# Attention ahead of a mixture of experts: query spreading in one round, V behind the first scores, fewer dummy matmuls

### Which function is being tuned?

```python
x = x + tanh(g_xattn) * xattn(layernorm(x), ctx, ctx, mask)      # 16 heads of 8, 128 queries, 128 keys
x = x + tanh(g_ffn) * moe(layernorm(x))                          # 8 experts, top 2 by sigmoid gate, and a shared one
# xattn: q = LN(x) Wq.T; k, v = ctx Wk.T, ctx Wv.T
#        softmax(where(mask, q.k / sqrt(8), -1e9)) @ v, heads joined, @ Wo.T
# moe:   sum_e w_e * (gelu(h Wu_e.T + bu_e) Wd_e.T + bd_e) + 0.1 * shared(h),  h: 256 tokens x 128, F = 512
```

### What does the change do?

The queries of both sequences are spread in one round into banks 0 to 3, beside the keys in 4 to 7; the banks of the later stages are renumbered accordingly. The projection of V moves from ahead of the query spreading to behind the first four units' scores. The scores of units 4 to 7 are formed as three and one, the turned scores of units 0 to 2 go into a block with the last of them, the second turn of the maxima goes ahead of the block of units 4 to 6, and one value product goes behind the first turn of the outputs. Of the five dummies between V and the scores one is left, and of twelve dummies behind attention six. GpSimd computes the second norm's inverse deviations after five weights in place of seven.

```diff
-    SPLIT_FIRST = 7
+    SPLIT_FIRST = 5
...
-        SCORE_BANK = (0, 1, 2, 3, 7, 0, 1, 2)
-        EXP_BANK = (4, 5, 6, 7, 3, 0, 1, 4)
-        PV_FIRST = [512 * 5 + P * u for u in range(4)] + [512 * 6 + P * j for j in range(3)] + [512 * 2]
+        SCORE_BANK = (4, 5, 6, 7, 3, 4, 5, 6)
+        EXP_BANK = (0, 1, 2, 3, 7, 4, 5, 0)
+        PV_FIRST = [512 * 1 + P * u for u in range(4)] + [512 * 2 + P * j for j in range(3)] + [512 * 6]
...
@@ ScalarE
             high_q(0)
+            high_q(1)
             act_e.wait_ge(s_ks, 1)
-            a.activation(k_parts[:, HALVES[0], :], spread_psum(HALVES[0], TOK), ACT.Copy).then_inc(s_kp_act, 1)
-            high_q(1)
+            a.activation(k_parts[:, HALVES[0], :], spread_psum(K_SPREAD, HALVES[0], slice(0, TOK)), ACT.Copy).then_inc(s_kp_act, 1)
             keep_q_half(0)
-            act_e.wait_ge(s_v, 1)
-            act_e.wait_ge(s_ones, 1)
-            a.activation(values[:, :, :, 0:DH], v_psum.rearrange("p (b h d) -> p b h d", b=NB, h=HEADS), ACT.Copy).then_inc(s_vc, 1)
             keep_q_half(1)
...
+            act_e.wait_ge(s_v, 1)
+            act_e.wait_ge(s_ones, 1)
+            a.activation(values[:, :, :, 0:DH], v_psum.rearrange("p (b h d) -> p b h d", b=NB, h=HEADS), ACT.Copy).then_inc(s_vc, 1)
             act_e.wait_ge(s_row, 16)
...
@@ VectorE
-            low_k()
             keep_xnT(0)
             keep_xnT(1)
+            low_k()
             low_q(0)
+            low_q(1)
             keep_k_half()
-            low_q(1)
             keep_q_half(0)
             keep_q_half(1)
-            for u in range(STRIPS + 1):
+            for u in range(STRIPS + 2):
                 maxima(u)
             low_maxT(0)
-            for u in range(STRIPS + 1, UNITS):
-                maxima(u)
+            maxima(6)
+            maxima(7)
...
@@ TensorE
-            def spread_q(b):
-
-                if b:
-                    pe.wait_ge(s_qp_act, b)
-                    pe.wait_ge(s_qp_dve, b)
-                else:
-                    pe.wait_ge(s_kp_act, 1)
-                    pe.wait_ge(s_kp_dve, 1)
-                pe.wait_ge(s_ql, b + 1)
+            def spread_q():
+
+                pe.wait_ge(s_ql, NB)
                 for g in range(GROUPS):
-                    mm(bank(SPREAD_BANK + g, 0, P), spread[strip(g), Q_HIGH, :], q_high[strip(g), seq(b)], start=True, stop=False)
+                    mm(bank(Q_SPREAD + g, 0, TOK), spread[strip(g), Q_HIGH, :], q_high[strip(g), :], start=True, stop=False)
...
             spread_k()
-            pe.wait_ge(s_wvo, 16)
-            for b in range(NB):
-                last = mm(v_psum[:, seq(b)], ctxT[:, seq(b)], wv, start=True, stop=True)
-            last.then_inc(s_v, 1)
-            keep_clock(2, into=2)
-            spread_q(0)
-            keep_clock(3, into=2)
+            keep_clock(1, into=3)
+            spread_q()
...
-            spread_q(1)
-            pe.wait_ge(s_vc, 1)
-            for u in range(4):
-                mask_scores(u)
+            pe.wait_ge(s_kp_act, 1)
+            mask_scores(0)
+            mask_scores(1)
+            pe.wait_ge(s_kp_dve, 1)
+            mask_scores(2)
+            mask_scores(3)
+            pe.wait_ge(s_qp_act, 1)
+            pe.wait_ge(s_qp_dve, 1)
+            block(score=range(4))
             pe.wait_ge(s_qp_act, NB)
             pe.wait_ge(s_qp_dve, NB)
-            scores(range(4))
+            project_v()
+            pe.wait_ge(s_mx, 1)
+            mask_scores(5)
             for u in range(3):
                 mask_scoresT(u)
-            shifted_scoresT((0, 1, 2), (), ())
+            pe.wait_ge(s_mx, 2)
+            mask_scores(6)
+            pe.wait_ge(s_vc, 1)
             mask_scores(4)
-            for u in (5, 6, 7):
-                pe.wait_ge(s_mx, u - 4)
-                mask_scores(u)
-            scores(range(4, 8))
+            block(score=(4, 5, 6))
+            pe.wait_ge(s_mx, 3)
+            mask_scores(7)
             turn_maxima(0)
+            block(score=(7,), turned=(0, 1, 2))
             pe.wait_ge(s_mx, 5)
             mask_scoresT(3)
-            shifted_scoresT((3,), (0, 1, 2), (0, 1, 2))
-            for u in (4, 5, 6):
+            block(turned=(3,), shift=(0, 1, 2), complete=(0, 1, 2))
+            mask_scoresT(4)
+            for u in (5, 6):
                 pe.wait_ge(s_mx, u + 1)
                 mask_scoresT(u)
-            shifted_scoresT((4, 5, 6), (3,), (3,))
             turn_maxima(1)
+            block(turned=(4, 5, 6), shift=(3,), complete=(3,))
             pe.wait_ge(s_ex, 1)
             mask_scoresT(7)
-            pv(0)
-            shifted_scoresT((7,), (4, 5, 6), (4, 5, 6))
-            shifted_scoresT((), (7,), (7,))
-            for u in range(1, 7):
+            block(turned=(7,), shift=(4, 5, 6), complete=(4, 5, 6))
+            block(shift=(7,), complete=(7,))
+            for u in range(6):
                 pv(u)
             turn_o(0)
+            pv(6)
             pv(7)
             turn_o(1)
             transpose_o(0)
             turn_o(2)
-            keep_clock(1, into=7)
             project_o(0)
-            keep_clock(1, into=7)
             transpose_o(1)
-            keep_clock(1, into=7)
             project_o(1)
-            keep_clock(6, into=7)
+            keep_clock(6, into=3)
             transpose_f(0)
-            keep_clock(2, into=7)
             transpose_f(1)
             pe.wait_ge(s_small, 16)
             gate(0)
-            keep_clock(1, into=6)
             gate(1)
```

More of the change, by code:

```diff
@@ L118, in build, with spread_psum @@
         k_psum, v_psum = bank(2, 0, TOK), bank(3, 0, TOK)
-        SPREAD_BANK = 4
+        K_SPREAD, Q_SPREAD = 4, 0
         HALVES = (slice(0, GROUPS // 2), slice(GROUPS // 2, GROUPS))
-        def spread_psum(groups, size):
-            first, count = SPREAD_BANK + groups.start, groups.stop - groups.start
-            return psum[:, 512 * first:512 * (first + count)].rearrange("p (g t) -> p g t", g=count)[:, :, 0:size]
-        SCORE_BANK = (0, 1, 2, 3, 7, 0, 1, 2)
-        EXP_BANK = (4, 5, 6, 7, 3, 0, 1, 4)
-        PV_FIRST = [512 * 5 + P * u for u in range(4)] + [512 * 6 + P * j for j in range(3)] + [512 * 2]
+        def spread_psum(first, groups, columns):
+            first, count = first + groups.start, groups.stop - groups.start
+            return psum[:, 512 * first:512 * (first + count)].rearrange("p (g t) -> p g t", g=count)[:, :, columns]
+        SCORE_BANK = (4, 5, 6, 7, 3, 4, 5, 6)
+        EXP_BANK = (0, 1, 2, 3, 7, 4, 5, 0)
+        PV_FIRST = [512 * 1 + P * u for u in range(4)] + [512 * 2 + P * j for j in range(3)] + [512 * 6]
         o_psum = [psum[:, first:first + P] for first in PV_FIRST]
         O_PIECES = ((0, (0, 1, 2, 3)), (1, (4, 5, 6)), (1, (7,)))
-        maxT_psum = [bank(b, 0, P) for b in (3, 2)]
-        oT_psum, wo_psum = [bank(b, 0, P) for b in (3, 5)], [bank(b, P, D) for b in (3, 5)]
-        xn2T_psum = [bank(b, 0, P) for b in (3, 5)]
+        maxT_psum = [bank(b, 0, P) for b in (7, 6)]
+        oT_psum, wo_psum = [bank(b, 0, P) for b in (7, 1)], [bank(b, P, D) for b in (7, 1)]
+        xn2T_psum = [bank(b, 0, P) for b in (7, 1)]
         gate_psum = [bank(n, 0, E) for n in (4, 7)]
@@ L238, in ones_for_maxima @@
                 pool.wait_ge(s_strip, 1)
+                pool.wait_ge(s_xn, NB)
                 halves = ident_strip[:, 0:2 * GROUPS].rearrange("p (h g) -> p h g", h=2)
@@ L286, in keep_q_half @@
             def keep_q_half(b):
-                act_e.wait_ge(s_qs, b + 1)
-                a.activation(q_parts[:, HALVES[0], seq(b)], spread_psum(HALVES[0], P), ACT.Copy).then_inc(s_qp_act, 1)
+                act_e.wait_ge(s_qs, 1)
+                a.activation(q_parts[:, HALVES[0], seq(b)], spread_psum(Q_SPREAD, HALVES[0], seq(b)), ACT.Copy).then_inc(s_qp_act, 1)
             act_e.wait_ge(s_k, 1)
@@ L404, in keep_k_half @@
                 dve.wait_ge(s_ks, 1)
-                v.tensor_copy(k_parts[:, HALVES[1], :], spread_psum(HALVES[1], TOK)).then_inc(s_kp_dve, 1)
+                v.tensor_copy(k_parts[:, HALVES[1], :], spread_psum(K_SPREAD, HALVES[1], slice(0, TOK))).then_inc(s_kp_dve, 1)
             def low_q(b):
@@ L411, in keep_q_half @@
             def keep_q_half(b):
-                dve.wait_ge(s_qs, b + 1)
-                v.tensor_copy(q_parts[:, HALVES[1], seq(b)], spread_psum(HALVES[1], P)).then_inc(s_qp_dve, 1)
+                dve.wait_ge(s_qs, 1)
+                v.tensor_copy(q_parts[:, HALVES[1], seq(b)], spread_psum(Q_SPREAD, HALVES[1], seq(b))).then_inc(s_qp_dve, 1)
             def maxima(u):
@@ L628, in spread_k, with project_v @@
                 for g in range(GROUPS):
-                    mm(bank(SPREAD_BANK + g, 0, TOK), spread[strip(g), K_HIGH, :], k_high[strip(g), :], start=True, stop=False)
+                    mm(bank(K_SPREAD + g, 0, TOK), spread[strip(g), K_HIGH, :], k_high[strip(g), :], start=True, stop=False)
                 for g in range(GROUPS):
```

(39 more changed lines are left out.)

### What does the profiler show before the change?

How to read it: one execution, slowest core, us unless ns; L and a number is a source line. 1 busy time by engine, 2 the same in 40 slices (tenths; PEclk the granted TensorE clock), 3 DMA queues, 4 the chain that set the end, 5 groups by cost and what they waited for, 6 DMA issues and landing times.

```text
span 63.1 us, 1383 instructions; the slowest of 8 cores (61.8 to 63.1 us)
## 1 busy us (share of the span) xinstructions
PE 57.4 (91%) x525; PEld 44.1 (70%) x525; DVE 30.8 (49%) x96; ACT 25.7 (41%) x62; POOL 34.4 (55%) x41
## 2 busy tenths in 40 slices
PE   2999858999979899999999999999999999999950
PEld 1335435455644596553498999999999999999930
DVE  1997861329687404777620599843030303060440
ACT  0802060420019469355319727272727271818000
POOL 4957100049699999935179993099999800000000
DMA  0579189999999972000000000000000000000011
GB/s 0 145 157 33 52 209 286 364 309 345 319 369 378 388 326 81 12 0 0 0 0 0 0 0 10 0 0 0 5 0 0 0 0 10 0 0 0 0 42 42
DMA packets 2758, 6.12 MB, mean 97 GB/s; under 512 B 560, under 2 KB 1456, under 8 KB 2752
## 3 DMA queue, kind: packets, MB, share of 16 engines
q1 hardware_dynamic: 2432, 5.86, 27.6%
q0 software_dynamic: 32, 0.04, 4.2%
q10 hardware_dynamic: 288, 0.15, 0.9%
HBM read 5.91 MB, written 0.13 MB: 96 GB/s over the span
## 4 chain that ended last, share of the span: by engine, by line
PE 76%; DMA 13%; DVE 4%; SPq 1%; issue 1%; ACT 1%
PE psum L809 26%; DMA wvo<-wvo_in 13%; PE psum L797 6%; PE psum L798 6%; PE psum L799 6%; PE psum L694 5%; PE psum L610 4%; PE psum L708 3%; PE psum L669 3%; PE psum L681 3%; PE psum L718 2%; PE psum L676 2%; PE psum L728 2%; PE psum L700 1%; DVE maxT L430 1%; PE psum L662 1%
## 5 line engine op out<-in xcount | busy, mean ns | idle before, releaser
L345 ACT ACTIVATE act<-psum,small 128x256 f32<-128x256 f32 x36 | 14.0, 477 | 12.8 <-PE psum L799 11.2
L809 PE MATMUL psum<-w_raw,act 128*128 128x128 f32 x144 | 17.4, 275 | 0.0
L809 PEld LDWEIGHTS psum<-w_raw,act 128*128 128x128 f32 x144 | 16.7, 192 | 0.2 <-issue 0.2
L579 DVE SCALAR_TENSOR_TENSOR moe<-psum,weight,moe 128x128 f32<-128x128 f32 x16 | 5.0, 347 | 14.6 <-PE psum L809 14.6
L234 POOL TENSOR_TENSOR w_low<-w_raw,w_high 128x512 fp32r<-128x512 f32 x9 | 11.5, 1282 | 0.0
L610 PE MATMUL psum<-idle 128*128 128x512 bf16 x33 | 10.5, 438 | 1.1 <-DVE idle L367 1.1
L230 POOL CAST w_high<-w_raw 128x512 fp32r<-128x512 f32 x9 | 5.5, 615 | 7.5 <-DMA w_raw<-wffn_in 7.5
L797 PE MATMUL psum<-f_high,w_high 128*128 128x256 f32 x32 | 9.5, 298 | 0.0
L798 PE MATMUL psum<-f_high,w_low 128*128 128x256 f32 x32 | 8.9, 279 | 0.0
L799 PE MATMUL psum<-f_low,w_high 128*128 128x256 f32 x32 | 8.9, 279 | 0.0
L610 PEld LDWEIGHTS psum<-idle 128*128 128x128 bf16 x33 | 3.7, 116 | 4.5 <-issue 2.2
(11 more groups left out here) (116 smaller groups left out, 73.8 us busy)
## 6 DMA issues: line engine op xcount, KB each, us to landing
w_raw<-wffn_in SPq DMA_DIRECT2D x9, 512.0 KB, 12.3
bd_rows<-bd_in SPq DMA_DIRECT2D x1, 576.0 KB, 14.9
ctxT<-ctxT_in ACTq DMA_DIRECT2D x1, 128.0 KB, 2.8
x<-x_in SPq DMA_DIRECT2D x1, 128.0 KB, 3.1
wkq<-wkq_in SPq DMA_DIRECT2D x1, 128.0 KB, 3.2
wvo<-wvo_in SPq DMA_DIRECT2D x1, 128.0 KB, 7.9
out<-moe SPq DMA_DIRECT2D x2, 64.0 KB, 1.5
row<-row_in POOLq DMA_DIRECT2D x1, 37.0 KB, 7.6
```

The source lines that it names most:

```text
L345: a.activation(act[:, n % ACT_SLOTS, :], up_psum(n), ACT.Gelu, bias=bu[:, n:n + 1]).then_inc(s_ge, 1)
L579: v.scalar_tensor_tensor(moe[:, b, :], y_psum(i, b), weight[:, b, i:i + 1], before[:, b, :], ALU.mult, ALU.add).then_inc(s_moe, 1)
L809: last = mm(y_psum(i, b), act[:, (FC * i + c) % ACT_SLOTS, seq(b)], w_raw[:, i, F + P * c:F + P * (c + 1)], start=(c == 0), stop=(c == FC ...
```

### How long did it take before?

| | us |
|---|---|
| median of 3 executions | 65.12 (64.32 to 65.47) |
| the profiled execution: its own time | 64.81 |
| the profiled execution: span of the slowest core (0) | 63.1 |
| spans of the eight cores | 61.8 to 63.1 |
| granted TensorE clock, every core | 1.00 |
| TensorE busy (matmul) | 57.4, 91% of the span |
| VectorE / ScalarE / GpSimd busy | 30.8 / 25.7 / 34.4 |
| the chain that ended last: TensorE / DMA / VectorE | 76% / 13% / 4% |

### What was expected?

One TensorE chain, attention then nine experts, was taken as the bound. Core 0's 2.8 + 1.0 - 0.5 + 0.1 = 3.4 us, less jitter, left 3.0: 62.1 us, between 61.2 and 63.7.

### What happened to the run time?

Faster: a run takes 3.4% less time than it did.

| | before | after |
|---|---|---|
| median, us | 65.09 (64.32 to 65.47, 4 runs) | 62.77 (62.19 to 62.88, 4 runs) |
| ratio after / before | | 0.966, 95% interval 0.955 to 0.978 |
| profiled execution, its own time | 64.81 | 62.85 |
| its span, slowest core | 63.1 (core 0) | 61.1 (core 5) |
| spans of the eight cores | 61.8 to 63.1 | 59.9 to 61.1 |

The account below looks back on a forecast made before the run.

Parts of the forecast that it names:

- The front: Before the first scores, core 0: one query round, V no longer waiting for wvo; scores at about 10.5 us, 2.8 earlier.
- The middle: First scores to last shifted block: VectorE's maxima set the pace, scores fill their gaps; a further 1 us gained.
- Behind attention: Value product behind the first turn and its later ScalarE copy give back about 0.5 us; missing dummies give 0.1 to 0.2.
- The slowest core: Across cores: core 0 gains 3.4 us, core 2 about 2.1; less another late core's jitter, 3.0 us counts.
- The way to the other side: Before the experts: six fewer dummies, TensorE's clock may fall to half, giving back 2 to 3.5 us; time 65.5 us.

### Why was the prediction right in its outcome, and which of its terms missed?

The kernel went from 65.09 to 62.77 us (ratio 0.966, interval 0.955 to 0.978). The prediction said 62.1, between 61.2 and 63.7.

**The main cause.** The gain is in the stretch from the end of the key spreading to the first scores. On a core that had the `wvo` transfer in time it fell from 3.52 us to 1.74, and the rest of the kernel together became 0.08 us longer, so such a core gained 1.70 us. What made the stretch fall is above all that the queries are spread in one round in banks of its own. In the kernel before, the keys and two query rounds went through the same four banks. With V moved behind the scores but these two rounds kept, the stretch was 3.37 us, with its five dummies and without them. Without them TensorE was seen to stand 0.85 us for the copies of the keys and 0.73 us for the copies of the first round. In the changed kernel it waits for neither, and the stretch is 1.63 us shorter. The single round came with another order of the copies on ScalarE and VectorE and with four dummies fewer; no run separates these from it.

V's place is the smaller part, and its share depends on the order in which the two are made. Moved first, with two rounds, it gave 0.15 us in this stretch and cost 0.49 us behind it, and the kernel was slower (65.06 against 64.57 us). Moved last, with one round, it gave 0.36 us, and it took the wait for the `wvo` transfer off late cores.

**The front: right.** The prediction put the first scores at 10.5 us on a core whose keys are spread at 8.7, so 1.8 us behind; measured 1.74. It found this from what the query round needs, and not by adding up what had been taken out. That was the sound way: V's row (0.71 us) and those of five dummies (0.59 and 0.82) sum to 2.1 us of TensorE's time, and taking both out of the two-round kernel shortened the stretch by 0.15.

**The middle: mis-sized.** From the first scores to the last shifted block 1.0 us was to be gained; it was 0.73 (9.73 to 9.00). With the old order of blocks put back into the changed kernel this stretch was 10.22, so the new order is worth 1.22. The prediction did not count V, which now runs inside: in the old order V costs 0.49 there. In the new order it costs nothing, as TensorE stood 0.87 us for a maximum when V was taken out, and the stretch was 9.08. So the reason given, that VectorE's maxima are the pace, holds in the new order. In the old one VectorE itself waits for TensorE: its fifth maximum stands 0.96 us for its scores, where the new order leaves 0.36.

**Behind attention: mis-sized, the step that cost most.** The prediction had 0.5 us given back by the one value product behind the first turn and its late ScalarE copy, and 0.1 to 0.2 won by missing dummies. The stretch from the last shifted block to the second norm's transposition grew by 0.81 us (6.74 to 7.55). The placement of that product makes 0.69 of it: put back ahead of the turn, the product filled idle time and the kernel took 62.16 us, 0.6 less. That leaves 0.12. Unit 0's product, which the prediction did not count, moved behind the blocks in the same change; with the old order of blocks and this product back, the stretch was 0.22 shorter. Together 0.69 and 0.22 would be more than the 0.81, so the two overlap, and how much of the 0.12 is unit 0's product stays open. The six dummies left out are worth 0.02: put back, the kernel took 62.75 us.

**The slowest core: the right kind of allowance, too small.** Core 0's own work was to become 3.4 us shorter. Up to the second norm's transposition it became 2.83 shorter: 2.91 in front, of which 1.13 is the late `wvo`, and 0.08 lost behind. Behind the transposition the kernels are alike, at 33.3 us. The prediction took 0.4 us off for other late cores. The span of the slowest core fell by 2.0, so 0.8 came off, twice the 0.4. Of the 1.13 only 0.43 counted, since core 3's keys were spread at 9.39, later than core 0's 8.69; and in the changed kernel the slowest core's keys were spread at 9.53, another 0.14 later. The medians differ by 2.3. For a core that had `wvo` in time the prediction said 2.1 and the traces say 1.70. The 1.70 is the safer figure: beside 13 other executions of the kernel before, with a median of 64.57 us, the changed kernel with six dummies put back took 62.75, a gain of 1.8 us. That `wvo` was late less often in those is likely but was not traced.

**The way to the other side** was the clock, behind attention, as the stretch there would be mostly idle. It was not: TensorE was busy 1.30 to 1.86 of each 2 us, and its clock was granted in full (core 5):

```profile
22.00:24.00 2.00, 1.51 (x23) 1.07 (x24) 0.60 (x3) 0.66 (x2) 0.00 (x0) 1.00 0.24 82
24.00:26.00 2.00, 1.38 (x9) 0.79 (x7) 1.43 (x7) 0.69 (x3) 0.00 (x0) 1.00 0.00 0
26.00:28.00 2.00, 1.86 (x9) 0.84 (x9) 1.56 (x7) 1.35 (x2) 0.96 (x2) 1.00 0.00 0
28.00:30.00 2.00, 1.30 (x9) 1.06 (x9) 1.53 (x7) 0.56 (x2) 0.18 (x2) 1.00 0.00 0
```

The danger is real, at another place. In the two-round kernel with V behind the scores, leaving out the five front dummies left TensorE busy 0.50, 0.44 and 0.48 of three microseconds on core 2; the clock fell to 0.50, 1.2 GHz, and the kernel took 74.03 us. The forecast's price for a fallen clock, 2 to 3.5 us, took it to be down for 3.5 us of the experts' work, which no row shows; here it stayed down for over 20 us. The Trainium skill, in "TensorE: Matmul & The Clock Gate", section "HAM oscillation — how this bites in real kernels", tells of a kernel in which TensorE's long waits for transfers bring the clock to half rate again and again. This case differs in kind: the waits were of 0.84 and 0.73 us on that core, for copies, and the clock fell once in the kernel. The change could leave out four of the five front dummies at full clock; that this is because the single round took away the waits that they had filled is inferred from the two traces, as the single round was not run with five dummies.

### What carries over to other kernels?

Before work is taken off an in-order engine, ask what its successor would then wait for: here 2.1 us of matmuls could go for a gain of 0.15, as long as the keys and two rounds of queries shared four banks. When a stage is reordered, follow the engine that copies its results too: a product moved one place back cost 0.69 us through a ScalarE copy, though TensorE had 0.38 us idle for it. Dummies that fill waits cost nothing and may hold the clock: here six were worth 0.02 us, and five others nothing at full clock, but without these five 26 of 32 cores lost it. Take dummies out together with the wait, not before it.

### What did the runs show of the hardware that was not expected?

Which cores lose the clock changes from one execution to the next, and the loss is dear. In the two-round kernel with V behind the scores and the five front dummies out, core 7 had TensorE busy for 0.20, 0.44 and 0.78 us of the three microseconds from 9 to 12 and kept the full clock (span 62.8), while core 2, with nearly the same waits (0.84 and 0.73 us), dropped to half and got it back only between 32 and 36 us (span 72.6), though TensorE was busy all of the 8 us ahead of that. Over the four executions 26 of 32 cores lost it, with a mean granted clock of 0.834 to 0.949, and never the same set. With the dummies in, the same was seen on single cores: one of the kernel before at 0.949 (68.53 us), and one of the changed kernel with V ahead of the query spreading at 0.947 (66.39 us).

The start differs between cores by about a microsecond, and the granted clock doesn't show it. The first dummies of the changed kernel, core 5, 512 columns each:

```profile
1.11 4.87 PE L610 MATMUL psum<-idle 128*128 128x512 bf16 x11 [1.11 <-DVE idle L367]
```

That is 0.44 us for each, where the six of the same shape behind attention took 1.46, or 0.24 for each, at a granted clock read as 1.00 in every microsecond of both. On core 4 of the same execution the eleven had ended at 4.96 instead of 5.98. The Trainium skill, in "TensorE: Matmul & The Clock Gate", section "What's actually happening", gives an idle array half the clock rate until it has been busy. The durations here agree, the clock column does not. The key spreading ended between 8.35 and 9.53 us on the eight cores, and the slowest core was the one where it ended last.
